# A scan-unit kernel under new slots: a table for each engine's part, and tables of its own for the first group

### What does this kernel compute?

```python
def block(x, ctx):
    x = x + mamba(layernorm(x))            # in_proj 256->1024, conv of 4, silu, x_proj, rmsnorm, dt = softplus(...)
                                           # h_t = exp(dt*A)*h_{t-1} + dt*u*B_t  (512 channels x 16 states)
                                           # y = sum_n h*C_t + u*D;  y * silu(gate) @ out_proj
    x = x + mlstm(q=layernorm(x), k=ctx, v=ctx)   # 4 heads of 64, gates by cumulative sums, head norm
    nodes = {-1: layernorm(x)}
    for c in range(6):                     # q, k, v from earlier nodes through edge weights, 8 heads of 32
        q, k, v = edge(c, nodes)
        nodes[c] = act_w[c] * mha(q, k, v) + q
    return x + layernorm(nodes[5])
```

### What does the change do?

The steps of a scan unit are split into four lists: spreading loads (SP), decays (ACT), feed, weigh, scan and gather (DVE), and adds (PE). Each has slots of its own, in quarters, with a separate table for group 0 and a shift for each later group; the input and cross stages, the preparation and the warming matmuls have new slots too. The number of instructions stays. In the head norm of the cross stage, the wait behind the last multiplication moves to the start of the step that reads its result.

```diff
--- before.py
+++ after.py
@@ -70,22 +70,20 @@
 FSLOTS = len(F_STEPS)
 
 A_STEPS = [("a", "in", k) for k in range(11)]
-U_STEPS = [("u", "bc", 0), ("u", "ch", 0), ("u", "bc", 1), ("u", "ch", 1), ("u", "bc", 2), ("u", "bc", 3)]
-U_STEPS += [("u", "feed", 0)]
+SPREAD_STEPS = [("u", "bc", 0), ("u", "ch", 0), ("u", "bc", 1), ("u", "ch", 1), ("u", "bc", 2), ("u", "bc", 3),
+                ("u", "ch", 2), ("u", "ch", 3)]
+DECAY_STEPS = [("u", "dec", h) for h in range(2 * UNITS)]
+UNIT_STEPS = [("u", "feed", 0)]
 for _k in range(UNITS):
-    U_STEPS += [("u", "dec", 2 * _k), ("u", "dec", 2 * _k + 1)]
     if _k >= 1:
-        U_STEPS += [("u", "weigh", _k - 1)]
+        UNIT_STEPS += [("u", "weigh", _k - 1)]
     if _k + 1 < UNITS:
-        U_STEPS += [("u", "feed", _k + 1)]
-    U_STEPS += [("u", "scan", _k)]
-    if _k % CUNITS == 1 and CUNITS < _k < (IC - 1) * CUNITS:
-        U_STEPS += [("u", "ch", _k // CUNITS + 1)]
-    if _k >= 1:
-        U_STEPS += [("u", "add", _k - 1)]
-        if _k % CUNITS == 0:
-            U_STEPS += [("u", "gather", _k // CUNITS - 1)]
-U_STEPS += [("u", "weigh", UNITS - 1), ("u", "add", UNITS - 1), ("u", "gather", IC - 1)]
+        UNIT_STEPS += [("u", "feed", _k + 1)]
+    UNIT_STEPS += [("u", "scan", _k)]
+    if _k >= 1 and _k % CUNITS == 0:
+        UNIT_STEPS += [("u", "gather", _k // CUNITS - 1)]
+UNIT_STEPS += [("u", "weigh", UNITS - 1), ("u", "gather", IC - 1)]
+SUM_STEPS = [("u", "add", k) for k in range(UNITS)]
 X_STEPS = [("x", "ml", k) for k in range(5)]
 X0_STEPS = X_STEPS + [("x", "hs", 0)]
 for _h in range(XH):
@@ -94,33 +92,67 @@
 X_STEPS += [("x", "norm", 0), ("x", "out", 0), ("x", "out", 1)]
 X0_STEPS += X_STEPS[-3:]
 P_STEPS = [("p", "prep", n) for n in range(3 * NODES)]
-
-A_AT = [-101, -70, -68, -67, -65, -64, -62, -59, -56, -45, -42]
-U_AT = [-44, -40, -40, -39, -34, -34, -32, -32, -32, -32, -32, -32, -32, -29, -29, -29, -25, -25, -25, -25, -24,
-        -23, -23, -22, -21, -21, -19, -18, -17, -17, -17, -17, -17, -15, -14, -14, -14, -14, -12, -12, -11, -10,
-        -4, -4, -4, -3, -2, -2, -2, -2, 0, 0, 0, 2, 2, 2, 2, 2, 6, 6, 6, 6, 9, 9, 9, 10, 10, 10, 10, 10, 11, 11,
-        11, 13, 13, 13, 13, 13, 16, 16, 16, 16, 18, 19, 21, 22, 22, 22, 22, 22, 22, 23, 24, 25, 25, 26, 26, 28,
-        28, 28, 28, 29, 29, 31, 33, 33, 35, 35]
-X_AT = [26, 37, 41, 42, 45, 47, 48, 50, 54, 55, 56, 57, 57, 58, 63, 64]
-P_AT = [-416, -414, -412, -362, -312, -205, -86, -81, -67, -46, -36, -32, -25, -19, -16, -5, -3, -1]
-
-
-A_SH = [-284, -8, 2, 2, 2, 2, 2, 2]
-U_SH = [-11, 1, 1, 1, 1, 1, 1, 1]
-X_SH = [0, 1, 1, 1, 1, 1, 1, 1]
-AT = (("a", A_STEPS, A_AT, A_SH), ("u", U_STEPS, U_AT, U_SH), ("x", X_STEPS, X_AT, X_SH))
-
-ORDER = [(FSLOTS * g + n, 0, g, n, step) for g in range(NG) for n, step in enumerate(F_STEPS)]
-for _rank, (_name, _steps, _at, _shift) in enumerate(AT):
-    ORDER += [(FSLOTS * (g - 1) + at + _shift[g], 1 + _rank, g, n, step)
-              for g in range(NG) for n, (step, at) in enumerate(zip(_steps if g or _name != "x" else X0_STEPS, _at))]
-ORDER += [(at, 4, 0, n, step) for n, (step, at) in enumerate(zip(P_STEPS, P_AT))]
-
 WARM_FIRST = 10
 W_STEPS = [("w", "warm", n) for n in range(24)]
-W_AT = [-608, -506, -477, -434, -426, -406, -300, -274, -255, -252, -248, -248, -246, -245, -243, -243, -243,
-        -236, -227, -227, -194, -155, -146, -82]
-ORDER += [(at, 5, 0, n, step) for n, (step, at) in enumerate(zip(W_STEPS, W_AT))]
+
+AT = dict(
+    a0=[-536, -518.25, -517.25, -511, -497.5, -491.5, -470, -459, -450.75, -434.5, -434],
+    a1=[-100.25, -69.75, -68.75, -66.25, -65, -63.75, -62.25, -58.5, -57.25, -45, -42.75],
+    us0=[-516.75, -507, -507, -427.75, -427.75, -419.75, -411.75, -411],
+    us1=[-33.25, -29.5, -28.5, -25.75, -25.75, -25.5, -25.5, -8],
+    ua0=[-202, -201.75, -200.75, -197, -193.5, -193.5, -193.5, -171.25, -169, -164.25, -159.25, -138, -133,
+        -120.25, -112.75, -93, -77.25, -76.75, -76.75, -76.75, -64.5, -63.5, -62.25, -61.25, -61.25, -58.75,
+        -58.25, -58.25, -52.5, -51, -49.25, -49.25],
+    ua1=[-32, -31.75, -31.75, -31.75, -27.5, -23.5, -21.75, -21.75, -17.5, -16.75, -16.75, -16.75, -13, -12.5,
+        -2.5, -2.25, 1.5, 2, 7.25, 9.25, 12.5, 12.5, 12.5, 13.75, 17, 17.5, 20.5, 22.25, 25, 28.75, 30.75, 32],
+    uv0=[-173.5, -173.5, -170.5, -156.75, -148.75, -148.75, -145.25, -137.25, -132.5, -130.25, -127.5, -127, -119,
+        -115.5, -113, -113, -113, -112, -112, -108.75, -108.75, -96.5, -96.5, -90.5, -85.5, -82.5, -77.5, -73.5,
+        -72.5, -72.5, -72.5, -72.5, -68, -68, -68, -67.25, -63, -54.5, -54.5, -54.5, -54.5, -54.5, -54.5, -54.5,
+        -54.5, -49.25, -49.25, -49.25, -38, -38, -33, -32.25],
+    uv1=[-31.5, -30.25, -30.25, -28, -28, -27.5, -26.25, -24.5, -22.75, -20.5, -19.25, -19.25, -17.25, -17.25,
+        -16.25, -13.75, -12.5, -12.25, -11.5, -3, 0.25, 0.75, 0.75, 1.75, 3.5, 3.5, 3.5, 6, 7.25, 10.5, 10.5,
+        10.5, 10.5, 10.5, 15.75, 17.5, 17.5, 17.5, 18.25, 20.75, 21.75, 21.75, 21.75, 23.25, 24.25, 24.25, 25.25,
+        27.5, 31.25, 31.5, 32, 35.25],
+    up0=[-220, -220, -217, -217, -106, -106, -76.5, -72.75, -67.75, -67.75, -67.75, -66.75, -52.75, -52.75,
+        -48.75, -48.75],
+    up1=[-24.25, -22.75, -17, -15, -2.75, -1.75, 2, 6, 10.25, 14.25, 20.25, 22.25, 25.25, 31.5, 33.25, 36.5],
+    x0=[-88.25, -30.25, -27.75, -24, -22, -19.75, -19.25, -19, -17.75, -17.75, -11.5, -11.5, -8.25, -8.25, -5.75,
+       -1.75],
+    x1=[32.75, 37, 41.25, 42.5, 45.5, 47, 48.5, 50.25, 53.25, 55, 56, 57.25, 57.25, 59, 63, 64.25],
+    p=[-502.75, -502.25, -501, -434.25, -430, -430, -131.75, -111.5, -70.25, -54.25, -49.75, -47.75, -22.75,
+      -22.75, -22.25, -2, -0.75, 1.75],
+    w=[-633.5, -633.5, -632.25, -627.75, -624.75, -624, -621, -596.5, -593, -592, -583, -554.25, -481.25,
+      -481.25, -481, -445.75, -439.75, -412.5, -402.75, -397.75, -383.75, -383.75, -381.75, -380.25],
+)
+SHIFT = dict(
+    a1=[-10.75, 2, 2, 2, 2, 2, 2],
+    us1=[0.5, 21.75, -3.25, 6.25, -0.25, 18.75, 19.25],
+    ua1=[0.75, 1, 0.75, 0.75, 0.75, 0.75, 1],
+    uv1=[1, 1, 1, 1, 1, 1, 1.25],
+    up1=[1, 1.25, 0.75, 1, 1, 1, 1.25],
+    x1=[1, 1, 1, 1, 1, 1.25, 1.25],
+)
+
+ORDER = [(FSLOTS * g + n, 0, g, n, step) for g in range(NG) for n, step in enumerate(F_STEPS)]
+for _rank, (_name, _steps, _groups) in enumerate((
+        ("a0", A_STEPS, (0,)),
+        ("a1", A_STEPS, range(1, NG)),
+        ("p", P_STEPS, (0,)),
+        ("ua0", DECAY_STEPS, (0,)),
+        ("ua1", DECAY_STEPS, range(1, NG)),
+        ("up0", SUM_STEPS, (0,)),
+        ("up1", SUM_STEPS, range(1, NG)),
+        ("us0", SPREAD_STEPS, (0,)),
+        ("us1", SPREAD_STEPS, range(1, NG)),
+        ("uv0", UNIT_STEPS, (0,)),
+        ("uv1", UNIT_STEPS, range(1, NG)),
+        ("w", W_STEPS, (0,)),
+        ("x0", X0_STEPS, (0,)),
+        ("x1", X_STEPS, range(1, NG)))):
+    for _k, g in enumerate(_groups):
+        _shift = SHIFT[_name][_k] if _name in SHIFT else 0
+        ORDER += [(FSLOTS * max(g - 1, 0) + at + _shift, 1 + _rank, g, n, step)
+                  for n, (step, at) in enumerate(zip(_steps, AT[_name]))]
 ORDER = [(step, g) for _, _, g, _, step in sorted(ORDER)]
 
 
@@ -1154,11 +1186,12 @@
                 m_chain.link(v.tensor_tensor(hn, hn, hva[:].unsqueeze(2).broadcast_to(wide), ALU.mult))
                 hb = hrow[:, :, :, 0:XD]
                 scale = rowv[:, 0:1, :].rearrange("p o (h d) -> p o h d", h=XH)
-                m_chain.link(v.tensor_tensor(hb, hb, scale.broadcast_to([P, GB, XH, XD]), ALU.mult))
+                m_chain.mark(v.tensor_tensor(hb, hb, scale.broadcast_to([P, GB, XH, XD]), ALU.mult))
 
             def mlstm_out(i, step):
                 if step == 1:
                     return
+                m_chain.wait(m_chain.n)
                 xi = xr[i % 2]
                 heads_of = xi[:].rearrange("p b (h d) -> p b h d", h=XH)
                 v.tensor_tensor(heads_of, heads_of, hrow[:, :, :, 0:XD], ALU.add).then_inc(sig["x2_ready"], 1)
```

### What did one profiled run look like?

One profiled execution on the slowest core, in us unless ns is written; L12 is line 12 of the kernel. 1 busy time (PEld: TensorE's weight loads), 2 busy tenths in 40 slices (PEclk: granted clock), 3 DMA queues, 4 the chain that ended last, 5 costly groups with the idle time before them and its releaser, 6 DMA issues.

```text
span 1224.7 us, 27095 instructions
## 1 busy us (share of the span) xinstructions
PE 1102.9 (90%) x11540; PEld 842.8 (69%) x11540; DVE 980.0 (80%) x1219; ACT 733.8 (60%) x1728; POOL 15.2 (1%) x32
## 2 busy tenths in 40 slices
PE   8866779999999998999899989999999988998886
PEld 6743456767777676777677767777777766776775
DVE  2398978799998998999999989999988989635122
ACT  3535442776577665776587657765676656544443
POOL 4000000000000000000000000000000000000000
PEclk9777686999999999999999999999999999999998
DMA  6631523013110412041112201041104120000000
GB/s 203 204 115 58 161 93 120 36 36 106 44 62 11 131 36 70 7 134 36 36 37 82 86 17 61 17 124 45 52 11 131 35 62 1 2 2 10 2 1 10
DMA packets 52791, 76.08 MB, mean 62 GB/s; under 512 B 13696, under 2 KB 37504, under 8 KB 52672
## 3 DMA queue, kind: packets, MB, share of 16 engines
q1 hardware_dynamic: 51968, 73.81, 19.2%
q0 software_dynamic: 704, 0.56, 0.2%
HBM read 62.55 MB, written 10.75 MB: 60 GB/s over the span
## 4 chain that ended last, share of the span: by engine, by line
PE 62%; DVE 10%; ACT 8%; issue 3%; DVEq 0%; ACTq 0%
PE ps L632 7%; PE heads L642 7%; PE ps L710 6%; PE ps L703 5%; PE ps L613 5%; PE heads L663 4%; PE heads L671 4%; PE ps L535 4%; PE ps L502 3%; DVE mx L1171 3%; PE ps L559 2%; PE ps L688 2%; PE heads L688 1%; PE heads L613 1%; PE ps L690 1%
## 5 line engine op out<-in xcount | busy, mean ns | idle before, releaser
L1071 DVE TENSOR_TENSOR_SCAN ring<-dec,ring 128x1024 f32<-128x1024 f32 x128 | 292.0, 2281 | 1.7 <-ACT dec L844 1.2
L844 ACT ACTIVATE dec<-dts,a_neg 128x254 f32<-128x254 f32 x512 | 220.0, 500 | 16.8 <-DVE ring L1071 16.7
L1171 DVE TENSOR_REDUCE mx<-heads 128x16 f32<-128x2048 f32 x48 | 109.7, 2286 | 65.3 <-PE heads L663 64.7
L1080 DVE TENSOR_TENSOR ring<-ring,cs 128x1024 f32<-128x1024 f32 x128 | 156.0, 1218 | 1.9
L1064 DVE TENSOR_TENSOR ring<-dtus,bs 128x1024 f32<-128x1024 f32 x128 | 155.1, 1217 | 2.3 <-PE ps L535 1.8
L917 ACT ACTIVATE pr<-heads 128x512 f32<-128x512 f32 x192 | 99.1, 603 | 41.3 <-PE heads L676 41.3
L535 PE MATMUL ps<-ring,fold 128*32 128x256 f32 x1024 | 88.6, 416 | 26.3 <-DVE ring L1080 26.2
L710 PE MATMUL ps<-aT,wo_f 128*128 128x256 f32 x384 | 94.1, 387 | 8.0 <-DVE aT L1180 8.0
L703 PE MATMUL ps<-node,we_f 128*128 128x256 f32 x384 | 99.2, 403 | 0.0
L632 PE MATMUL ps<-node,wq_f 128*128 128x256 f32 x384 | 94.9, 390 | 3.4 <-ACT node L932 3.4
L642 PE MATMUL heads<-wv_f,node 128*128 128x256 f32 x384 | 94.1, 388 | 0.0
(11 more groups left out here) (183 smaller groups left out, 1753.5 us busy)
## 6 DMA issues: line engine op xcount, KB each, us to landing
dts<-dt_rows SPq DMA_DIRECT2D x31, 512.0 KB, 3.9
dtus<-dt_rows SPq DMA_DIRECT2D x31, 512.0 KB, 5.1
node<-in_w_edgeT SPq DMA_DIRECT2D x18, 256.0 KB, 3.1
bs<-bc_rows SPq DMA_DIRECT2D x32, 128.0 KB, 5.0
cs<-bc_rows SPq DMA_DIRECT2D x32, 128.0 KB, 5.1
dt_rows<-dt SPq DMA_DIRECT2D x32, 128.0 KB, 2.4
dt_rows<-th SPq DMA_DIRECT2D x32, 128.0 KB, 2.5
xin<-in_x SPq DMA_DIRECT2D x8, 256.0 KB, 3.1
```

The lines of the kernel that those rows point to most:

```text
L844: last = fn(dec[k % 2][:, blk, :, 1:L], dts[c % 2][:, blk, :].rearrange("p (b t) -> p b t", b=GB)[:, :, 1:L], ACT.Exp, scale=a_neg[:, c, b ...
L1071: v.tensor_tensor_scan(states, dec[k % 2][:].rearrange("p k b t -> p (k b t)"), states, 0.0, ALU.mult, ALU.add).then_inc(sig["state"], 1)
L1080: v.tensor_tensor(states[:], states[:], cs[:, q:q + 1, :].broadcast_to([P, BLKS, T]), ALU.mult).then_inc(sig["outflow"], 1)
L1171: v.tensor_reduce(mx[:].rearrange("p (h s) -> p h s", h=HPC)[:, :, 0:STEPS], heads[:].rearrange("p h (s k) -> p h s k", s=STEPS), AX.X, AL ...
```

### How long did it take before?

| | |
|---|---|
| median of 3 runs | 1229.7 us (1226.66 to 1229.77) |
| span of the profiled execution | 1224.7 us |
| PE busy | 1102.9 us (90%) |
| DVE busy | 980.0 us (80%) |
| ACT busy | 733.8 us (60%) |
| HBM traffic over the span | 60 GB/s |

### Did it help?

The edit cost 0.78% of the run time.

The changed kernel takes 1239.3 us (median of 4 runs, 1238.0 to 1240.5), against 1229.7 us (1226.7 to 1232.2) for the kernel before in the same comparison. The ratio is 1.0078, with an interval of 1.0055 to 1.0101: slower by 9.6 us, where 1222 us were forecast. The profiled execution has a span of 1236.2 us, against 1224.7 us. Of the kernel with the three steady orders and the start put back, the one execution that was profiled ran at a granted clock of 0.72 and took 1446.4 us; it is left out, and what is said of that kernel rests on its nine other runs.

The account below looks back on a forecast made before the run. PE was taken to bound the feed-forward work from 213 to 1006 us, DVE the stretch from 60 to 213 us. Gains of 7 and 2 us less 1.5 us lost took 1229.7 us to 1222 us, range 1209 to 1234 us.

Parts of the forecast that it names:

- the steady tables hardly differ: Steady groups: adds, scans and cross stages sit within about one slot of before, one scan fewer finished before slot 0.
- quarter slots might save one or two microseconds: Steady groups: finer slots may save one or two microseconds in all of PE's largest waits.
- The waits that the forecast named: PE, steady groups: transposes behind the layer norm, 9.0 us in 7, and value products behind ml_buf, 6.8 us in 5.
- That DVE's work bounds the steady periods: Rival in the follow-up: DVE's work sets the periods, 801.5 of 903.1 us busy, PE's waits only move; no chance given.
- 7 us won: First group: scan units spread anew win back about 7 us of DVE's 16.7 us idle before the feed-forward work.
- 1.5 us lost: Start: first preparation ahead of the second convolution half on DVE; half starts near 28 us, silu about 1.5 us later.
- The sum's further 2 us: A 2 us gain added to the 7 us in the forecast's sum, its source not stated there.
- the one scan less ahead of the feed-forward work: Start, DVE: one scan less ahead of the feed-forward helps; 2.28 us, with feed and weigh near 4.7 us.
- about 4 us were forecast: Start: the second lot of weights can be requested about 4 us earlier, shielding the next preparation.
- The forecast's strongest way to be slower: Seven steady periods: later scan unit and new stage order cost PE over 1 us each, front unchanged: 1237 us; slower 0.18.

### Why was the prediction wrong?

**The main cause: three orders around one dependent chain, repeated in every period.** The forecast said that the steady tables hardly differ and that quarter slots might save one or two microseconds there. That is the step that failed: from the first group's start to the last's the changed kernel takes 910.4 us, the kernel before 903.2 us. A slot is a place in a queue, not a time, and in three places two instructions changed sides within one to two slots. At the output of node 0 of the feed-forward stage, ACT computes two normalizers, DVE makes the two halves of aT (the attention result) from them, and PE's output matmul takes one half after the other. The change put a half decay (0.8 us to the next start) between the normalizers, a gather between the two multiplications, and took a mean-square matmul out of the gap that PE has before the next scores. Together they lengthen the stretch from this output matmul to the scores of node 1 from 7.01 to 8.19 us in six periods.

Putting these three orders alone into the kernel before took it from 1228.3 to 1234.4 us (ratio 1.0061, 1.0039 to 1.0083), with 910.4 us from the first group's start to the last's. Putting all three back in the changed kernel gave 903.3 us there and 1234.1 us in all, so none of the three was needed that early. Put back one after the other, the decay is worth 0.33 us of the 1.18 us, the mean-square step 0.43 us and the gather 0.42 us; the decay's 0.8 us don't show while the gather is there too, as the two delay the same half of aT.

**The waits that the forecast named did shrink, but others grew by more.** From the first to the last group PE's waits for the layer norm fell from 12.6 to 9.3 us, more than the one or two microseconds that were hoped for. Its waits for aT rose from 6.9 to 11.2 us and the idle time with no releaser ahead of the scores from 3.3 to 5.9 us. In all, PE idled 59.2 us instead of 54.7 us and was busy 2.8 us longer.

**That DVE's work bounds the steady periods doesn't fit.** DVE has 801.5 us of work in the kernel before from first to last group and 801.8 us in the changed one, while the time grew by 7.2 us; and the three orders, which leave this work as it is, move the time both ways.

**The start: forecast 7 us won and 1.5 us lost, measured 4.2 us lost in the profile.** Against the forecast this step missed by about as much as the steady one. The 7 us that were to come out of DVE's 16.7 us of idle time did not come: its idle time up to the feed-forward start rose to 22.3 us. That the idle time is there was read rightly; that another order of the queues would fill it was assumed, with no wait named that would go. The sum's further 2 us can be read as the quarter slots' gain or as the one scan less ahead of the feed-forward work. The first turned into the 7.2 us lost, and the second wasn't there: both kernels have started 23 scans by the feed-forward start.

The convolution half did move behind the first weight preparation, and the silu of u came 4.5 us later (36.4 instead of 31.9 us), three times the 1.5 us forecast, because the gate projections on PE moved back with it. The weights of the next preparation were requested 2.9 us earlier (about 4 us were forecast), but no wait for them shows in either kernel. What made up for the delay was a thing that the forecast didn't name: PE's clock. The eight matmuls of the x projection took 1.97 us at full clock (2.4 GHz) in the changed kernel, against 3.75 us at half clock (1.2 GHz) before, and ran at full clock in all seven comparable traces of kernels with the changed start. So the first scan starts at 58.6 us in the changed kernel, against 59.1 us, and at 58.8 to 61.7 us in the six others; that it was even earlier is luck.

**Where the start loses it is known, not by which order.** From the feed of unit 14 to the feed-forward start the kernel before takes 80.2 us, as does the one with the three steady orders put into it, and the changed kernel and its six variants with comparable traces take 85.2 to 86.9 us. In the changed kernel 3.9 us of the 5.3 us are lost by group 0's last gather. Visible there are PE's weight preparation 3 (9 us) ahead of two folds, DVE's wait of 2.62 us for that preparation's bias matmuls, a wait of 3.27 us for a load queued behind eight weight loads, and one unit more ahead of the gate scans (7.8 us from the layer norm to them, 9.9 us after). Putting back the load order alone (1238.4 us), the load order and the first bias step (1239.2 us), or the load order, the whole preparation and the extra unit (1241.0 us) left the start where it was: each time the wait turned up a few instructions further on. With the three steady orders put back as well, this last set of edits took 1231.2 us against 1234.1 us without it, but the intervals overlap. One order that all these kernels share was never put back: DVE's weighing of unit 13 stands behind two operations of group 1's input stage, at 142.8 us in the changed kernel and at 136.5 us before. PE's fold waits for it, 1.0 us in the changed kernel and 6.8 us with the preparation moved behind it. The cause of the start's share stays open; the weighing is a candidate that no run tests.

**The other side was named, with half its reason.** The forecast's strongest way to be slower was PE waiting in each steady period by more than a microsecond, at 1237 us. It was 1.2 us in six periods, with the start 4.2 us later on top. It should have had more than 0.18: the forecast took tables that agree within a slot for nearly equal, though the profile of before had PE's waits as short ones at few places (9.0 us in 7, 6.8 us in 5), which is where a swap of neighbours counts.

**The moved wait of the head norm** got no term in the sum and none shows: in group 0 the addition that reads the result starts 0.72 us after the last multiplication in the changed kernel. In the kernel before it was 1.52 us, with two weight operations between them that fill the rest.

### What carries over to other kernels?

Where engines issue fixed queues, judge a new schedule by the orders that it swaps, not by how far slots move: list the pairs that changed sides beside each chain that passes through two or three engines, and take the length of the operation put between as the most that the swap can cost (the decay's 0.8 us showed as 0.33 us beside the gather). In this chain filler belonged behind the last operation that another engine waits for, not between two of them, and the matmul that fills a known gap earned its place only there. Such an order isn't right everywhere: in group 6, where the queues hold less beside it, the gather ahead of both multiplications made the same stretch 8.53 us instead of 7.43 us. Idle time is no gain until the wait that ends it is named and shown to be on the path.

### What was not expected of the hardware?

The same order of instructions gave starts of quite different length. Up to the feed of unit 14 of group 0 the changed kernel and its six comparable variants issue the same order, and this feed starts at 131.7, 132.0, 133.4, 134.0, 134.0, 135.9 and 138.0 us; the kernel before and the one that differs from it only later have it at 133.1 and 132.9 us. In the slowest of them (138.0 us) the clock records have PE at half clock (1.2 GHz) for 23.9 us from 89.0 us on, in the changed kernel for 6.8 us there, and in the slowest one feed waits 6.0 us for PE's fold. The Trainium skill, page "TensorE: Matmul & The Clock Gate", section "Part 1: The HAM clock gate (the "warmup" mystery)", says that how many matmuls at kernel start run at the low clock varies from run to run of one kernel; these starts agree. So a kernel whose start has many short PE pauses can't be judged by one execution: the kernel with only the decay put back took 1239.6 to 1244.0 us in four executions although its steady stretch was shorter by 0.33 us in each of six periods.

The time at half clock between first and last group (stretches that began after the first group's start) differed as well, 20.5 to 34.1 us in kernels whose matmuls there are the same, and the two lowest values (20.5 and 23.9 us) fell on kernels with the shortened stretch, while the kernel before, with the same stretch, has 27.3 us. Most of the half-clock stretches begin near the end of each period, where PE waits up to 1.9 us for the last layer norm, and about 50 us into it. Whether the shorter stretch brought them down, or chance did, these runs can't tell.
